# Linear attention with keys and values ahead of queries, woven with the masked maxima of a graph layer

## The edit

The queries' projection, done ahead of keys and values before, is now done chunk by chunk after them: chunks 0 and 1 before the key-value sum, chunk 2 behind it. The weights of keys and values have a semaphore pair of their own, and those of the queries another. VectorE and ScalarE take the five key blocks first, each behind two masked maxima on VectorE, then the three query chunks; eight maxima are left for the end of a range. Each key bank waits for the denominators' chunk that lay in it, and each output for its own query chunk. On the queue that issues the DMAs the loop over pairs is unrolled.

```diff
@@ loads, on the DMA-issuing queue @@
-                    sp.wait_ge(w_used, p + 1)
-                    for n in range(3):
-                        sp.dma_start(w[:, :, n], ... bass.ds(p * P, P)]).then_inc(loaded, 16)
+                    sp.wait_ge(kv_used, p + 1)
+                    for n in (1, 2):
+                        load_w(p, n, kv_loaded)
+                    sp.wait_ge(q_used, p + 1)
+                    load_w(p, 0, q_loaded)
...
-                pairs(sp, body)
+                for p in range(KT):
+                    body(p, p - 1 if p else None)
@@ TensorE @@
-                with pe.Fori(0, KT) as p:
-                    pe.wait_ge(loaded, 48 * p + 48)
-                    pe.wait_ge(taken, 3 * p + 1)
-                    project_T(pe, ps[0:3], w[:, :, 0], src).then_inc(projected, 1)
+                def body(p, q):
+                    def queries(n):
+                        c0, wd = CHUNKS[n]
+                        for kk in range(KT):
+                            op = pe.matmul(ps[n][:, 0:wd], w[:, kk, 0], src[:, kk, c0:c0 + wd], start=(kk == 0), stop=(kk == KT - 1))
+                        op.then_inc(projected, 1)
+
+                    pe.wait_ge(kv_loaded, 32 * p + 32)
                     for t in range(NT):
+                        if t % 2 == 0 and q is not None:
+                            pe.wait_ge(taken, 3 * q + min(max(t // 2, 1), 3))
...
-                    pe.wait_ge(projected, 6 * p + 6)
-                    pe.sem_inc(w_used, 1)
-                    pe.wait_ge(elus, 8 * p + 8)
+                    pe.wait_ge(projected, 8 * p + 5)
+                    pe.sem_inc(kv_used, 1)
+                    pe.wait_ge(q_loaded, 16 * p + 16)
+                    queries(0)
+                    queries(1)
+                    pe.wait_ge(elus, 8 * p + 5)
                     for t in range(NT):
                         op = pe.matmul(ps[3][:, 0:256], k[:, t], v1[:, t], start=(t == 0), stop=(t == NT - 1))
                     op.then_inc(kv_sum, 1)
+                    queries(2)
+                    pe.wait_ge(projected, 8 * p + 8)
+                    pe.sem_inc(q_used, 1)
                     pe.wait_ge(kv_s, 2 * p + 2)
                     for n, (c0, wd) in enumerate(CHUNKS):
+                        pe.wait_ge(elus, 8 * p + 5 + n + 1)
@@ VectorE, after the change @@
+                    for b in range(5):
+                        most(2 * b, 2 * b + 2)
+                        if b == 1 and q is not None:
+                            invert(q)
+                        if b == 3 and q is not None:
+                            norm(q)
+                        dve.wait_ge(projected, 8 * p + b + 1)
                         ... minimum of the keys, copy of the values ...
+                        dve.wait_ge(exps, 8 * p + b + 1)
                         ... ELU of the keys ...
+                    for n, (c0, wd) in enumerate(CHUNKS):
+                        if n == 2:
+                            dve.wait_ge(kv_sum, p + 1)
+                            for h in range(2):
+                                dve.tensor_tensor(kv[:, h], ps[3][:, h * P:(h + 1) * P], g.pair_mask[:, :], ALU.mult).then_inc(kv_s, 1)
+                        dve.wait_ge(projected, 8 * p + 5 + n + 1)
                         ... minimum of the queries ...
+                        if n < 2:
+                            most(10 + n, 11 + n)
+                        dve.wait_ge(exps, 8 * p + 5 + n + 1)
                         ... ELU of the queries ...
+                    most(12, n2)
```

More of the change, by code:

```diff
@@ L1018, in stage_mix0 @@
         ones_s = g.sem("mix0_ones")
-        loaded = g.sem("mix0_w_loaded")
-        w_used = g.sem("mix0_w_used")
+        kv_loaded = g.sem("mix0_kv_loaded")
+        q_loaded = g.sem("mix0_q_loaded")
+        kv_used = g.sem("mix0_kv_used")
+        q_used = g.sem("mix0_q_used")
         projected = g.sem("mix0_projected")
@@ L1051, in spread @@
                 def spread(q):
-                    sp.wait_ge(taken, 3 * q + 4)
+                    sp.wait_ge(taken, 3 * q + 3)
                     for h in range(2):
@@ L1060, in spread, with load_w @@
                                      inv_dram[NT * h:NT * (h + 1), :].rearrange("(o b) n -> o (b n)", o=1).partition_broadcast(64)).then_inc(inv_loaded, 16)
+                def load_w(p, n, landed):
+                    sp.dma_start(w[:, :, n], w_qkv.rearrange("(k f) (n m) -> f k n m", f=P, n=3)[:, :, n, p * P:(p + 1) * P]).then_inc(landed, 16)
                 def body(p, q):
-                    sp.wait_ge(w_used, p + 1)
-                    for n in range(3):
-                        sp.dma_start(w[:, :, n], w_qkv.rearrange("(k f) (n m) -> f k n m", f=P, n=3)[:, :, n, bass.ds(p * P, P)]).then_inc(loaded, 16)
+                    sp.wait_ge(kv_used, p + 1)
[3 more added lines that the diff above has]
+                    load_w(p, 0, q_loaded)
                     for h in range(2):
@@ L1079, in _ @@
                 pool.memset(v1[:, :, P:2 * P], 1.0).then_inc(ones_s, 1)
-                pool.sem_inc(w_used, 1)
+                pool.sem_inc(kv_used, 1)
+                pool.sem_inc(q_used, 1)
                 pool.sem_inc(maxed, 1)
-                pool.sem_inc(taken, 1)
             @block.tensor
@@ L1103, in _ @@
                     op.then_inc(kv_sum, 1)
+                    queries(2)
+                    pe.wait_ge(projected, 8 * p + 8)
+                    pe.sem_inc(q_used, 1)
                     pe.wait_ge(kv_s, 2 * p + 2)
                     for n, (c0, wd) in enumerate(CHUNKS):
+                        pe.wait_ge(elus, 8 * p + 5 + n + 1)
                         pe.matmul(ps[4 + n][:, 0:wd], kv[:, 1], query[:, c0:c0 + wd], start=True, stop=True)
                         pe.matmul(ps[n][:, 0:wd], kv[:, 0], query[:, c0:c0 + wd], start=True, stop=True).then_inc(outs, 1)
+                pairs(pe, body)
             @block.scalar
@@ L1111, in body @@
                 def body(p, q):
+                    for b in range(5):
+                        act.wait_ge(lows, 8 * p + b + 1)
+                        act.activation(k_low[:, 2 * b:2 * b + 2], k_low[:, 2 * b:2 * b + 2], ACT.Exp).then_inc(exps, 1)
                     for n, (c0, wd) in enumerate(CHUNKS):
-                        act.wait_ge(lows, 8 * p + n + 1)
+                        act.wait_ge(lows, 8 * p + 5 + n + 1)
                         act.activation(q_low[:, c0:c0 + wd], q_low[:, c0:c0 + wd], ACT.Exp).then_inc(exps, 1)
-                    for b in range(5):
-                        act.wait_ge(lows, 8 * p + b + 4)
-                        act.activation(k_low[:, 2 * b:2 * b + 2], k_low[:, 2 * b:2 * b + 2], ACT.Exp).then_inc(exps, 1)
                     for n, (c0, wd) in enumerate(CHUNKS):
@@ L1150, in most @@
                                                      ALU.subtract, ALU.max, pair_max[:, b, h:h + 1]).then_inc(maxed, 1)
[L1152 to L1162, removed]
-                    for b in range(5):
-                        dve.wait_ge(projected, 6 * p + b + 2)
+                    for b in range(5):
+                        most(2 * b, 2 * b + 2)
[4 more added lines that the diff above has]
+                        dve.wait_ge(projected, 8 * p + b + 1)
                         kvb = ps[3 + b][0:TT, 0:512].rearrange("p (t n m) -> p t n m", t=2, n=2)
@@ L1167, in body @@
                         dve.tensor_copy(v1[:, 2 * b:2 * b + 2, 0:P], kvb[:, :, 1])
[L1168 to L1172, removed]
+                        dve.wait_ge(exps, 8 * p + b + 1)
                         dve.scalar_tensor_tensor(out=k[:, 2 * b:2 * b + 2], in0=kvb[:, :, 0], scalar=0.0, in1=k_low[:, 2 * b:2 * b + 2],
                                                  op0=ALU.max, op1=ALU.add).then_inc(elus, 1)
[L1175 to L1179, removed]
+                    for n, (c0, wd) in enumerate(CHUNKS):
[4 more added lines that the diff above has]
+                        dve.wait_ge(projected, 8 * p + 5 + n + 1)
+                        dve.tensor_scalar(q_low[:, c0:c0 + wd], ps[n][:, 0:wd], 0.0, None, ALU.min).then_inc(lows, 1)
+                        if n < 2:
+                            most(10 + n, 11 + n)
+                        dve.wait_ge(exps, 8 * p + 5 + n + 1)
+                        dve.scalar_tensor_tensor(out=query[:, c0:c0 + wd], in0=ps[n][:, 0:wd], scalar=0.0, in1=q_low[:, c0:c0 + wd],
+                                                 op0=ALU.max, op1=ALU.add).then_inc(elus, 1)
+                    most(12, n2)
                     dve.wait_ge(maxed, n2 * p + n2 + 1)
```

## The program it belongs to

```python
qkv = (x @ w_qkv).reshape(B, N, 3, H, D)
q, k, v = (jnp.transpose(qkv[:, :, i], (0, 2, 1, 3)) for i in range(3))
q = jax.nn.elu(q) + 1.0
k = jax.nn.elu(k) + 1.0
attn = jnp.einsum('bhnd,bhmd->bhnm', q, k)
attn = attn / jnp.sum(attn, axis=-1, keepdims=True)
out = jnp.einsum('bhnm,bhmd->bhnd', attn, v)
```

```python
e = jax.nn.leaky_relu(a1[src] + a2[dst], negative_slope=NEG_SLOPE)
m = jax.ops.segment_max(e, dst, num_segments=n)
```

## Baseline

| quantity | value |
| --- | --- |
| median of 3 runs | 3147.64 us (3145.5 to 3149.25) |
| profiled execution, its own time | 3149.65 us |
| profiled execution, span | 3147.9 us |
| TensorE (PE) busy | 2710.3 us, 86% |
| VectorE (DVE) busy | 1647.6 us, 52% |
| ScalarE (ACT) busy | 762.6 us, 24% |
| mean granted TensorE clock | 0.942 |
| first weight load of the stage issued | at 312.56 us |
| output projection of the next stage, first matmul | at 642.85 us |

### Its profile

How to read it: one execution, slowest core, us unless ns; L and a number is a source line. 1 busy time by engine, 2 the same in 40 slices (tenths; PEclk the granted TensorE clock), 3 DMA queues, 4 the chain that set the end, 5 groups by cost and what they waited for, 6 DMA issues and landing times. The chain is left out here.

```text
span 3147.9 us, 31226 instructions
## 1 busy us (share of the span) xinstructions
PE 2710.3 (86%) x10263; PEld 1756.7 (56%) x10263; DVE 1647.6 (52%) x2729; ACT 762.6 (24%) x1348; POOL 94.3 (3%) x105
## 2 busy tenths in 40 slices
PE   3765899986888759899999968799999999895998
PEld 2434676643434345555677745467667667563665
DVE  7663687727999854500255646335345344274222
ACT  0113111103665511100011116232342332210111
POOL 0000000000000000000000000200000000000222
PEclk9996999988999959899999979799999999896999
DMA  0004221141221000100100010300000000257542
GB/s 5 0 1 134 68 62 56 39 123 49 56 59 45 25 19 25 35 0 0 39 27 23 12 35 0 118 15 24 20 5 24 20 5 9 63 167 265 141 83 46
DMA packets 96321, 153.08 MB, mean 49 GB/s; under 512 B 19162, under 2 KB 70594, under 8 KB 95588
## 3 DMA queue, kind: packets, MB, share of 16 engines
q1 hardware_dynamic: 90168, 133.40, 14.2%
q0 software_dynamic: 6048, 18.31, 2.7%
HBM read 121.80 MB, written 32.63 MB: 49 GB/s over the span
## 5 line engine op out<-in xcount | busy, mean ns | idle before, releaser
L964 PE MATMUL bank<-gat_ring,ft_one 125*128 125x418 f32 x720 | 278.7, 528 | 65.1 <-DVE gat_ring L914 65.1
L1925 PE MATMUL bank<-att_prob,att_v 125*128 125x418 f32 x720 | 306.1, 515 | 6.7 <-ACT att_raw L1976 6.7
L2026 DVE TENSOR_REDUCE att_top<-bank 125x1 f32<-125x418 f32 x360 | 201.2, 588 | 134.9 <-PE bank L1896 133.1
L1968 ACT ACTIVATE att_prob<-bank 125x418 f32<-125x418 f32 x360 | 160.7, 522 | 367.5 <-PE bank L1914 367.2
L964 PEld LDWEIGHTS bank<-gat_ring,ft_one 125*128 125x128 f32 x720 | 130.0, 191 | 211.8 <-DVE gat_ring L914 108.3
L1149 DVE CUSTOM_DVE_ANT_0 counts_T<-a_wide,no_edge 125x1250 bf16<-125x1250 f32 x120 | 174.9, 1458 | 34.0 <-DVE pair_max L1149 14.6
L877 ACT ACTIVATE gat_ring<-gat_ring,a_cols 125x1250 f32<-125x1250 f32 x120 | 159.3, 1335 | 126.4 <-DVE gat_ring L909 125.6
L909 DVE SCALAR_TENSOR_TENSOR gat_ring<-v_wide,a_shift,u_wide 125x1250 f32<-125x1250 f32 x120 | 180.2, 1503 | 9.4 <-DMA v_wide<-uv_rows_dram 9.4
L452 PE MATMUL bank<-mix_proj_w,o_T 128*125 128x384 f32 x480 | 162.0, 500 | 20.1 <-DMA mix_proj_w<-in_L_mix_w_proj_dram 15.9
L914 DVE SCALAR_TENSOR_TENSOR gat_ring<-gat_ring,counts_T 125x1250 f32<-125x1250 f32 x120 | 173.6, 1447 | 0.2 <-ACT gat_ring L877 0.2
L1896 PE MATMUL bank<-att_k_a,att_q_a 128*125 128x418 f32 x360 | 165.6, 505 | 8.0 <-DVE att_k_b L2010 3.5
(11 more groups left out here) (399 smaller groups left out, 3801.9 us busy)
## 6 DMA issues: line engine op xcount, KB each, us to landing
moe_w<-in_L_ffn_w_dram SPq DMA_DIRECT2D x16, 1152.0 KB, 13.3
counts_T<-in_L_mix_w_qkv_dram SPq DMA_DIRECT2D x18, 384.0 KB, 4.4
mix_w<-in_L_mix_W_qkv_dram SPq DMA_DIRECT2D x18, 384.0 KB, 3.4
att_w<-in_L_ffn_qkv_w_dram SPq DMA_DIRECT2D x18, 384.0 KB, 4.2
a_wide<-a_rows_dram SPq DMA_DIRECT2D x12, 546.9 KB
u_wide<-uv_rows_dram SPq DMA_DIRECT2D x12, 546.9 KB
v_wide<-uv_rows_dram SPq DMA_DIRECT2D x12, 546.9 KB
counts_dram<-counts_T SPq DMA_DIRECT2D x1, 5468.8 KB
```

The source lines that it names most:

```text
L964: op = pe.matmul(ps[3 * h + n][:, 0:w], ft_one[:, h, j], ring[:, i % SLOTS, c0:c0 + w], start=(j == 0), stop=(j == NT - 1))
L1925: op = pe.matmul(ps[n][:, 0:wd], v[r % 2][:, j, h:h + 2], prob[:, i % 2, c0:c0 + wd], start=(j == 0), stop=(j == NT - 1))
L1968: act.activation(prob[:, i % 2, c0:c0 + wd], ps[3 + n][0:TT, 0:wd], ACT.Exp, scale=0.125).then_inc(exped, 1)
L2026: dve.tensor_reduce(top[:, t, n:n + 1], bank[0:TT, 0:wd], AX_X, ALU.max).then_inc(side_free, 1)
```

## Expected

VectorE's loop of 48.7 us, above TensorE's about 47.5, was taken to bound a turn. Saving 8.5 us at the start and 10.5 in five turns, losing 10.5 at the end, net 8.5, gave 3139 us, range 3131 to 3147.

## On the chip

New time over old: 0.9972, so close to no change.

The median fell from 3146.52 to 3137.87 us (ten runs each): 8.65 us less, a ratio of 0.9972 with a 95% interval of 0.9963 to 0.9981. The profiled execution took 3137.18 us at a span of 3135.5 us.

The account below looks back on a forecast made before the run.

Parts of the forecast that it names:

- the start: From the stage's start to its first key-value sum: sum starts near 354.6 instead of 363.1, 8.5 us saved.
- the turns: From one range's key-value sum to the next: 48.7 us each, 2.1 saved in each of five, 10.5 us.
- the end: From last key-value sum to last reciprocal, behind eight masks: 23.9 us against 13.4, 10.5 lost.
- VectorE's loop: VectorE's order from last key ELU through query chunks, maxima and five key blocks becomes a loop of 48.7 us.
- the floor of TensorE: In each range: TensorE alone could turn it in about 47.5 us.
- The strongest way to the other side: Late denominators or unhidden exponentials stretch VectorE's loop to 53 us; turns lose 11, near 3161 us; slower by over 0.2%: 0.10.

## Review

### Why the prediction was right in its sum and where a step missed

The prediction said 3139 us, 8.5 us saved; it was 3137.87, 8.65 saved. The main cause of the gain is that TensorE stands still less in this stage: it starts its first projection with two of three weight parts, and in each later range query chunks run while VectorE finishes the last keys and masks the sum. From the first weight load to the first key-value sum it takes 41.38 us instead of 50.48, and five turns (from the sum of one range to that of the next) of 48.34 instead of 50.85 us save 12.55. Of this 10.87 is given back at the end, and 1.53 behind it, which leaves 9.25 by the two traces. The whole gain needs both halves of the change: the split load in the old order took 3141.92 us, the new order with one load for all three weight parts 3158.51, slower than the kernel before, which took 3146.96 beside them. Keys ahead of queries and the separate waits for each bank came together; they were not tried apart.

That the sum came so near is in part luck. Against the forecast the start was 0.6 us better and the turns 2.05, the end 0.37 worse and the way from the last reciprocal to the next stage 1.53, and these misses cancel to 0.75.

- The start, forecast as 8.5 us saved, gave 9.10 of the stage's own time. TensorE began 5.15 us after the load's issue instead of 8.40: 3.25 earlier, where the forecast had 2. The forecast's own terms for it (a start 2 us before 320.96, 27.5 for keys, 8.5 for two query chunks) add up to 355.0 and not to its 354.6, so to 8.1 saved. About 4 of the 9.10 us are only moved: the third query chunk no longer stands ahead of the first sum, but it stands behind the last. That the order and not only the load counts is shown by the old order with a split load: 4.42 us of the start, and nothing in the turns.
- VectorE's loop (from its last key ELU in one range to that in the next, with its wait for TensorE's sum and third query chunk) was forecast at 48.7 us and is 48.35; the parts were right within half a microsecond. Hence the turns saved 12.55 us and not 10.5.
- The step that missed is the floor of TensorE, the shortest turn that it could make if nothing else held it up. The forecast said that TensorE alone could turn a range in about 47.5 us, leaving VectorE's loop the clear bound. With VectorE's last eight maxima of each range cut to 64 of 1250 columns the turn was still 48.20, so the two loops stood 0.14 us apart. What was overlooked stands in the diff: TensorE waits twice in each range for the end of its own projections, in order to give the weight buffers back. With these two waits moved to the loading queue, and two maxima moved into VectorE's idle time, the turn was 47.01 us with TensorE busy throughout. With the waits moved alone it stayed at 48.33, with about 1.07 us of TensorE waiting for VectorE: that shows VectorE's loop as the bound of the changed kernel, by a hair. The miss cost the forecast nothing, since the larger loop counts, but it made moving work off VectorE look worth more than it was.
- The end, forecast at 23.9 us from last sum to last reciprocal, is 24.20. With the eight maxima cut short it is 17.24, and the denominators' DMA ends the wait: the maxima set it in the changed kernel, and make 6.96 of the 10.87 us lost. The other 3.91 come with the third query chunk, which now runs behind the last sum: the denominators are asked for 14.6 us after that sum's start instead of 10.62.
- Not forecast: from the last reciprocal to the next stage's first matmul the changed kernel takes 13.77 us instead of 12.24. Most of it lies between the issue of that stage's weights and the matmul: 4.59 us (627.71 to 632.30) instead of 3.22. The five other kernels with the new order, all with the loop over pairs unrolled on the loading queue, take 4.2 to 4.8 us there; the old order with a split load, which keeps that loop, takes 3.31. What in the new kernel does it stays open.
- The strongest way to the other side, VectorE's loop stretched to 53 us by late denominators or unhidden exponentials, did not happen: in the turn read VectorE waited 0.61 us for the third query chunk's exponential and 0.3 us for all others, the reciprocal and the normalisation did not wait there, and a key block cost 0.90 us from minimum to ELU, as before.

### What to carry to other kernels

When work is moved into another engine's gaps, add up the loop of every engine through the cross waits, from one event to the same event a turn later; after the change the two loops here were 48.34 and 48.20 us, and shortening either alone gave at most 0.14 us a turn, both together 1.3. Work put last in a range comes back as an end: eight maxima at 1.65 us were all but free in the turns (0.14 us a turn with all eight cut short) but moved the last reciprocal by 7 us (24.20 against 17.24 from the last sum). A wait of an engine for its own last result, only to hand a buffer back, belongs on the queue that wants the buffer; here that paid only once VectorE's loop was shortened as well (3130.88 us with both, 3138.87 with the waits alone, one run each).

### What the runs showed of the hardware that was not expected

TensorE's two waits for its own projections show 0.29 and 0.38 us of idle time, but cost 1.19 us a turn (48.20 with them, 47.01 without, with two maxima moved into VectorE's idle time in both). And in the kernel with the new order and one load for all three weight parts, the mean granted clock over the key projection was 0.94 in two ranges, behind waits for weights of 2.35 and 1.96 us, and 1.00 behind 2.12, 1.82 and 1.83 us. In the first of the two it stood at 0.50 (1.2 GHz) from 475 to 478 us. This cost 1.7 us each time (27.85 against 26.16); why it fell behind 1.96 us and not behind 2.12 is not shown. In the stage behind the change, where TensorE had stood idle 24.35 us instead of 15.94, the granted clock of the 18 us from its first matmul on was 0.87, before the change 0.83: the longer wait cost no clock there.
